# Relation stage of a graph network on groups of 11 tiles in four steps, edge dots moved to VectorE in layer 1, VectorE operands in PSUM

## The chip, the cores and the metric

The kernel runs on one core of a Trainium2 chip. The metric is the device time of one execution in microseconds, median over the runs, lower is better. The engines are TensorE (PE; its weight loads PEld), VectorE (DVE), ScalarE (ACT), GpSimd (POOL) and SyncE (SP); each has its own instruction stream, and they are ordered by semaphores alone.

## The reference

100000 nodes with 16 features x, 50000 edges sorted by dst, all float32. A layer norm and relu, four graph convolutions (16, 128, 128, 128, 16 features; normed weights, self loops of weight 2, relu between), added to x; then a layer norm and relu and a relation convolution with 90 types, added to x:

```python
def gcn(x, w, b):                      # layers 0 to 3
    return segment_sum(norm[:, None] * (x @ w)[src], dst) + b
h = relu(layernorm(x)); x = x + gcn_stack(h)
h = relu(layernorm(x))
W_rel = (w_comp @ V).reshape(90, 16, 16)
e = [h[src] @ Ws.T, he @ Ws.T, h[dst] @ Ws.T] @ Wa.T     # he: edge_attr, 16 features
msg = einsum('ei,eio->eo', h[src], W_rel[edge_type]) * e
x = x + segment_sum(msg, dst)
```

The middle part of e is the "edge dot" of every edge, he @ Ws.T with its third of Wa: 16 products and a sum.

## The kernel before

Nodes are held in 160 blocks of 625 (125 partitions x 5 columns). The edges of one block fit in three windows ("tiles") of 128 slots, so a stage goes through 160 blocks of three tiles. In layer 3 alone the edges of four blocks (a group, 40 in all) are covered by 11 tiles, and TILE_BLOCKS says which one or two blocks each tile touches: 19 pairs. For each tile POOL gathers 128 rows from device memory by an indirect DMA (`gather_blocks`, L1048; layer 3 L1647) with the indices that ACT copies (L1059). DVE or ACT makes a one-hot matrix of the slots' places, and PE multiplies it with the rows, which sums them by destination in PSUM. Each engine runs `step(t)` for t over the blocks, with `t.back(k)` for a block that is k behind; the first 8 steps (12 for SP in the wide layers) are written out, the rest stand in a loop of four blocks a turn. Row buffers are four blocks deep: POOL begins on block b when block b-4 has been used.

The stages, in time: setup (layer norm of x, lists of edges turned into per-slot scalars), degree (degrees by matmul with one-hots L736; POOL also computes all edge dots and gathers them by slot), layer 0 (`l_rowx` L1213, one-hots L1209, 16 features a row), layers 1 and 2 (wide: 128 features a row; one-hots L1502 for the columns; sums L1544; DVE's `l_post` L1517), layer 3 (placing L1683, sums L1756, `X` += L1702, and the second layer norm for four blocks at a time), relation ("rl").

In the wide layers SP's `load(b)` starts the own rows of block b in two parts (L141) and then the row of biases ("root", L1477) of block b-2, which lies in the one-hot's buffer as one more partition; the matmuls of a block need it. The one-hots have two buffers, so one-hot b waits for the sums of block b-2.

In the relation stage DVE compares the types of a block's slots with 90 columns (L1906), PE turns that (L1991) and multiplies it with W_rel, a 16 x 16 matrix for each slot, in `p_w` (L1999). DVE forms the products with the gathered rows (L1928), adds the two dots (L1932), reduces (L1934), scales (L1939) and places the messages by node column (`rl_msgx`, L1946, three tiles x 5 columns x 32); PE sums them (L1977) and adds X by an identity matmul (L1981). DVE takes the sums of the block before apart: the dst product (L1956) and its addition into X (L1963). The one-hot is made by ACT in two passes (L1887, L1893).

## Time and profile before

| | |
|---|---|
| median of 3 runs | 3371.3 us (3369.68 to 3373.31) |
| profiled execution | 3367.05 us, its span 3365.2 us |
| PE busy | 2586.0 us (77%) |
| POOL busy | 2406.0 us (71%), 2438 instructions |
| DVE busy | 2023.1 us (60%) |
| ACT busy | 1298.2 us (39%) |
| DMA moved | 321.35 MB, mean 95 GB/s |

Stages by the first gather: layer 0 starts at 248 us, layer 1 at 882, layer 2 at 1500, layer 3 at 2117, the relation stage at 2722. A share of busy time is a mean over stages; "issue" behind an idle time means that the engine waited for nothing that the profile shows.

### The profile page before, as it was taken

To read this page: it belongs to the slowest core of one execution; us is meant where nothing else is said; L and a number is where in the kernel's file an instruction comes from. 1 tells how busy PE (TensorE), PEld (TensorE's weight loads), DVE (VectorE), ACT (ScalarE), POOL (GpSimd) and SP (SyncE) were. 2 spreads that over 40 slices of the span, in tenths; PEclk is the share of its full clock that TensorE was granted. 3 is DMA by queue.
4 is the path that set the end of the run, shared out by engine and by line. 5 is a ranking of instruction groups with operands and counts; after the bars stand their busy time and mean duration, and the time that the engine had idled before them with its cause. 6 is when DMAs were issued, how large, how long until landed. Compare 5 with 4: busy or idle time off the path is not lost. (4 is left out here: it accounts for less than half of the span.)

```text
span 3365.2 us, 75469 instructions
## 1 busy us (share of the span) xinstructions
PE 2586.0 (77%) x17798; PEld 2407.3 (72%) x17798; DVE 2023.1 (60%) x4441; ACT 1298.2 (39%) x4134; POOL 2406.0 (71%) x2438
## 2 busy tenths in 40 slices
PE   1438888888799999989999999455555567777776
PEld 0437888888799899979999999455555556566565
DVE  7965554444466566554444444355555578888887
ACT  2204444444222222222222222445554435555555
POOL 1547777777577777767777777677777757777776
PEclk9999999999899999989999999555555579999999
DMA  6132333333587877865555555011111111111111
GB/s 112 42 88 69 91 93 89 94 92 90 141 229 220 220 228 222 226 184 149 149 151 147 149 149 142 13 19 17 18 18 18 18 15 18 16 16 18 16 16 17
DMA packets 282417, 321.35 MB, mean 95 GB/s; under 512 B 162534, under 2 KB 185420, under 8 KB 282299
## 3 DMA queue, kind: packets, MB, share of 16 engines
q1 hardware_dynamic: 179589, 187.64, 20.6%
q0 software_dynamic: 77200, 81.02, 13.1%
q10 hardware_dynamic: 25574, 52.09, 4.0%
q8 instruction: 20, 0.33, 0.0%
q14 instruction: 34, 0.28, 0.0%
HBM read 191.39 MB, written 129.92 MB: 95 GB/s over the span
## 5 line engine op out<-in xcount | busy, mean ns | idle before, releaser
L1048 POOL DMA_INDIRECT l_rows<-t,l_idx x960 | 912.5, 950 | 329.7 <-issue 270.2
L1502 DVE TENSOR_SCALAR l_oh<-l_nodes_by_column,l_scalars 127x365 f32<-127x365 f32 (+2 forms) x960 | 508.6, 584 | 555.8 <-PE l_p_sum L1544 546.1
L1544 PE MATMUL l_p_sum<-l_oh,l_rows 128*128 128x219 f32 (+5 forms) x3840 | 681.7, 326 | 45.2 <-DMA l_rows<-t,l_idx 37.8
L1544 PEld LDWEIGHTS l_p_sum<-l_oh,l_rows 128*128 128x128 f32 x3840 | 615.9, 191 | 101.4 <-issue 63.5
L1048 POOL DMA_INDIRECT rl_rows<-h_and_dot,rl_idx x480 | 484.8, 1010 | 173.9 <-issue 143.2
L1048 POOL DMA_INDIRECT l_rows<-y_narrow,l_idx x480 | 465.7, 970 | 146.3 <-issue 131.3
L1582 ACT ACTIVATE l_hiddenT<-l_p_sum 128x375 f32<-128x375 f32 (+1 forms) x640 | 241.5, 429 | 803.3 <-PE l_p_sum L1544 787.4
L1647 POOL DMA_INDIRECT l_rows<-y_narrow,l_idx x440 | 443.3, 1008 | 149.6 <-issue 133.7
L1756 PE MATMUL l_acc<-l_rowx,l_oh 128*125 128x80 f32 x1520 | 329.5, 417 | 266.3 <-DVE l_rowx L1683 266.3
L1756 PEld LDWEIGHTS l_acc<-l_rowx,l_oh 128*125 128x125 f32 x1520 | 322.2, 331 | 273.6 <-issue 273.6
L1554 PE MATMUL l_p_z<-W,l_hiddenT 128*125 128x128 f32 (+1 forms) x3200 | 393.7, 264 | 0.2
L1554 PEld LDWEIGHTS l_p_z<-W,l_hiddenT 128*125 128x125 f32 x3200 | 375.4, 189 | 0.4 <-issue 0.4
L1977 PE MATMUL rl_acc<-rl_msgx,rl_oh 128*125 128x160 f32 x960 | 203.2, 321 | 162.5 <-DVE rl_msgx L1946 162.5
L1977 PEld LDWEIGHTS rl_acc<-rl_msgx,rl_oh 128*125 128x125 f32 x960 | 140.5, 190 | 221.1 <-issue 220.8
L1537 PE MATMUL l_p_sum<-ident,l_own 125*128 125x125 f32 x1600 | 230.8, 275 | 21.8 <-DMA l_own<-t 21.8
L1999 PE MATMUL rl_p_w<-Wr,rl_typeT 90*128 90x256 f32 x960 | 237.3, 383 | 0.1
L1289 PE MATMUL l_acc<-l_rowx,l_oh 128*125 128x80 f32 x960 | 140.0, 284 | 114.7 <-DVE l_s L1256 82.1
L1213 DVE TENSOR_TENSOR l_rowx<-l_rows,l_scalars 128x240 f32<-128x240 f32 x160 | 65.8, 412 | 267.7 <-DMA l_rows<-y_narrow,l_idx 267.6
L1289 PEld LDWEIGHTS l_acc<-l_rowx,l_oh 128*125 128x125 f32 x960 | 123.3, 197 | 134.0 <-issue 133.1
L1325 PE MATMUL l_p_hidden<-l_sumT,W0x 85*128 85x125 f32 x1600 | 212.8, 281 | 0.0
L1336 PE MATMUL l_p_z<-W,l_hiddenT 128*125 128x128 f32 x1600 | 210.7, 281 | 1.6 <-DVE l_post L1278 1.4
L1537 PEld LDWEIGHTS l_p_sum<-ident,l_own 125*128 125x128 f32 x1600 | 189.5, 150 | 22.2 <-issue 22.2
(227 smaller groups left out, 3946.4 us busy)
## 6 DMA issues: line engine op xcount, KB each, us to landing
l_own<-t SPq DMA_DIRECT2D x320, 280.0 KB
t<-l_post SPq DMA_DIRECT2D x160, 280.0 KB
t<-l_post ACTq DMA_DIRECT2D x160, 280.0 KB
l_rows<-t,l_idx POOLq DMA_INDIRECT x960
l_rows<-y_narrow,l_idx POOLq DMA_INDIRECT x920, 2.4
l_own<-t SPq DMA_DIRECT2D x320, 32.5 KB
rl_rows<-h_and_dot,rl_idx POOLq DMA_INDIRECT x480, 2.4
h_and_dot<-l_h SPq DMA_DIRECT2D x40, 166.0 KB
```

The source lines that it names most:

```text
L1048: pool.indirect_dma_start(out=rows[:, b.slot, g, :], out_offset=None, in_=tab, in_offset=bass.IndirectOffsetOnAxis(ap=idx[:, b.slot, g:g + ...
L1289: mm = pe.matmul(acc[0:BP, t.par, 0:BC], oh[:, t.slot, g, :], rowx[:, t.par, g, :], start=g == 0, stop=g == G - 1)
L1325: mm = pe.matmul(p_hid[:, c * P:c * P + BP], W0x[:, c * H:(c + 1) * H], sumT[:, b.par, :], start=True, stop=True)
L1502: ins = dve.tensor_scalar(hot(b.par, g, 0, LIVE), nodes_cp[0:LIVE, :, lo // COLS:hi // COLS], sc[0:LIVE, b.slot, D0 + g:D0 + g + 1], sc[0: ...
L1537: pe.matmul(p_sum[:, b.par, k, at_c:at_c + BP], own[:, b.slot, c * H:(c + 1) * H], ident[0:BP, 0:BP], is_transpose=True, start=at_c == 0, ...
L1544: mm = pe.matmul(sum_bank(b.par, k, lo // COLS, hi // COLS), rows[:, b.slot, g, :], hot(b.par, g)[:, first:last, :], start=False, stop=g = ...
L1554: mm = pe.matmul(p_z[0:BP, b.par, c * F:(c + 1) * F], hidT[:, b.par, c, :], Wt[:, :], start=True, stop=True)
L1582: ins = act.activation(hidT[:, t.par, first:last, :], sum_bank(t.par, k), ACT.Relu, scale=2.0)
L1647: pool.indirect_dma_start(out=rows[:, r.slot, k, :], out_offset=None, in_=yn_tab, in_offset=bass.IndirectOffsetOnAxis(ap=idx[:, r.slot, k: ...
L1756: mm = pe.matmul(acc[0:BP, r.par, u, 0:BC], oh[:, r.par, at:at + BP], rowx[:, r.par, k, :], start=k == held[0], stop=k == held[-1])
L1977: mm = pe.matmul(acc[0:BP, b.par, 0:2 * BC], oh[:, b.slot, g, :], msgx[:, b.par, g, :, :].rearrange("p c f -> p (c f)"), start=g == 0, sto ...
L1999: mm = pe.matmul(p_w[:, b.par, g * C * C:(g + 1) * C * C], typT[:, b.par, g * P:(g + 1) * P], Wr[:, :], start=True, stop=True)
```

## The change

1. Setup and degree stage: the list of types is no longer gathered there, nor are the per-block scalars of the relation stage made; POOL no longer computes the edge dots, stores and gathers them.
2. Layer 0: the one-hot is made by three comparisons with one scalar per partition (125 columns each) instead of one over 375 columns.
3. Layer 1: DVE computes the edge dots in its first eight steps, one eighth (125 x 50 edges) in each, in place, behind the one-hot of its step. SP loads the attributes (two buffers, 400 KB each) behind own(b) and root(b-2), from the third on only when the dots two before are ready, and in step 11 waits for all dots, stores them and waits for the store.
4. Layer 3: the operands weights, s1, mean, inv and the three vectors lie in PSUM; the sums of a group take one bank; ACT stages the scalars in two copies. DVE builds the scalars of the relation stage for all groups, and POOL gathers types and edge dots by group (two list gathers), which PE turns and ACT copies.
5. Relation stage: a group of four blocks takes 11 tiles in four steps of 3, 3, 3 and 2. Types are compared by one tensor_scalar for each tile. The messages lie in a free part of `p_w`. The sums (19 matmuls a group) go to two banks, blocks 0 and 1 and blocks 2 and 3; X is no longer added by PE, and dst product, joining and addition to X are done by DVE once for two blocks. ACT makes the one-hot in place.

```diff
@@ setup @@
-                        for tile, tab in ((lanes_i[0], dst_tab), (lanes_w, w_tab), (lanes_i[1], src_tab),
-                                          (lanes_i[2], type_tab)):
+                        for tile, tab in ((lanes_i[0], dst_tab), (lanes_w, w_tab), (lanes_i[1], src_tab)):
...
@@ degree stage, gpsimd @@
-                        pool.wait_ge(s_vrel, 1)
-                        a3 = attr[:, :].rearrange("p (t f) -> p t f", f=C)
-                        for h in range(TP):
-                            pool.dma_start(attr[:, :], edge_attr.rearrange("(p t) f -> p (t f)", t=ET)
-                                           [:, h * TE * C:(h + 1) * TE * C]).then_inc(s_attr, 16)
-                            pool.wait_ge(s_attr, 16 * (h + 1))
-                            pool.tensor_tensor(a3, a3, v_rel[0:EP, C:2 * C].rearrange("p (a f) -> p a f", a=1)
-                                               .broadcast_to([EP, TE, C]), ALU.mult).then_inc(s_prod, 1)
...
-                        for q in range(NQ):
-                            pool.indirect_dma_start(
-                                out=lanes_te[:, q, :], out_offset=None, in_=te_tab.rearrange("(a e) -> a e", a=1),
-                                in_offset=bass.IndirectOffsetOnAxis(ap=begin_i[:, q:q + 1], axis=1)
-                                ).then_inc(s_tel, 16)
-                        pool.wait_ge(s_tel, 16 * NQ)
@@ layer 0, vector @@
-                            dve.tensor_tensor(
-                                oh[:, b.slot, :, :], nodes[:, 0:BP].rearrange("p (a n) -> p a n", a=1)
-                                .broadcast_to([P, G, BP]), spread(sc[:, b.slot, PN:PN + G], P, G, BP), ALU.is_equal)
+                            for g in range(G):
+                                dve.tensor_scalar(oh[:, b.slot, g, :], nodes[:, 0:BP], sc[:, b.slot, PN + g:PN + g + 1],
+                                                  ones[:, 0:1], ALU.is_equal, ALU.mult)
@@ layers 1 and 2, sync: load(b), after own(b) and root(b - 2) @@
+                            if not narrow and b.static and b.n < TP:
+                                if b.n >= 2:
+                                    sp.wait_ge(s_dot, b.n - 1)
+                                sp.dma_start(attr[:, b.par, :], edge_attr.rearrange("(p t) f -> p (t f)", t=ET)
+                                             [:, b.n * TE * C:(b.n + 1) * TE * C]).then_inc(s_attr[b.par], 16)
+                            if not narrow and b.static and b.n == TP + 3:
+                                sp.wait_ge(s_dot, TP)
+                                sp.dma_start(te_tab[0:E].rearrange("(p t) -> p t", t=ET), te_e[:, :]).then_inc(s_tes, 16)
+                                sp.wait_ge(s_tes, 16)
@@ layers 1 and 2, vector @@
+                        def edge_dots(h):
+                            a3 = attr[:, h % 2, :].rearrange("p (t f) -> p t f", f=C)
+                            dve.wait_ge(s_attr[h % 2], 16 * (h // 2 + 1))
+                            dve.tensor_tensor(a3, a3, v_rel[0:EP, C:2 * C].rearrange("p (a f) -> p a f", a=1)
+                                              .broadcast_to([EP, TE, C]), ALU.mult).then_inc(s_prod, 1)
+                            dve.wait_ge(s_prod, h + 1)
+                            dve.tensor_reduce(te_e[:, h * TE:(h + 1) * TE], a3, AX.X, ALU.add).then_inc(s_dot, 1)
+
                         def step(t):
                             if t.back(-2).has():
                                 onehot(t.back(-2))
+                            if not narrow and t.static and t.n < TP:
+                                edge_dots(t.n)
@@ layer 3: tiles in PSUM, lists @@
+            bank = ps(name + "_means_and_vectors", [P, 512], ph)
+            mean, vecs = bank[0:BP, 0:TN], bank[0:BP, TN:TN + 3 * C]
+            inv = ps(name + "_inv", [P, 512], ph)[0:BP, 0:TN]
+            cen, sq = [sb(name + "_" + k, [BP, TN, C], F32, ph)[:, :, :] for k in ("centred", "sq")]
+            return [mean, sb(name + "_var", [BP, TN], F32, ph), inv, cen, sq, vecs]
...
+            wts = ps("l3_weights", [P, 2, 512], ph)
-            s1 = sb("l3_s1", [BP, UNROLL, BC], F32, ph)
-            s2 = sb("l3_s2", [BP, UNROLL, BC], F32, ph)
+            own_sum = ps("l3_own_and_sum", [P, 512], ph)
+            s1 = own_sum[0:BP, 0:UNROLL * BC].rearrange("p (b g) -> p b g", g=BC)
...
+                        if r.static and r.n == 4:
+                            pool.wait_ge(s_gt, 1)
+                            group_lanes(lanes_tf, te_tab)
+
+                    def group_lanes(tile, tab):
+                        pool.indirect_dma_start(
+                            out=tile[:, :], out_offset=None, in_=tab.rearrange("(a e) -> a e", a=1),
+                            in_offset=bass.IndirectOffsetOnAxis(ap=begin_i[0:GROUPS, NQ:NQ + 1], axis=1)
+                            ).then_inc(s_gl, 16)
+                    group_lanes(lanes_t, type_tab)
...
+                            dve.tensor_scalar(scal_rg[:, :, :, MASK + j], col, float(j), covered_g[:, 0:1], ALU.is_equal,
+                                              ALU.mult)
...
-                                sc[:, r.slot, lo:hi, 1:SPG].rearrange("p k (c a) -> p k c a", a=1)
+                                wts[:, r.par, lo * COLS:hi * COLS].rearrange("p (k c a) -> p k c a", c=COLS, a=1)
...
-                        dve.tensor_tensor(own(X), own(X), s2[:, :, :], ALU.add).then_inc(s_x, 1)
+                        dve.tensor_tensor(own(X), own(X), s1, ALU.add).then_inc(s_x, 1)
@@ relation stage @@
+            TQ = tuple((lo, min(lo + G, GT)) for lo in range(0, GT, G))
+            HELD = [[k for k, (lo, n) in enumerate(TILE_BLOCKS) if lo <= u < lo + n] for u in range(UNROLL)]
...
+            def tiles_of(b):
+                lo, hi = TQ[b.slot]
+                return lo, hi, hi - lo
...
+            def msg(b):
+                lo, hi, n = tiles_of(b)
+                return p_w[:, b.par, WAY:WAY + n * 2 * C].rearrange("p (g k f) -> p g k f", g=n, k=2)
...
-                    gather_blocks(pool, h_tab, rows, idx, s_ix, s_g, s_m)
+                    def step(b):
+                        lo, hi, n = tiles_of(b)
+                        hold(pool, s_ix, b.n + 1)
+                        if b.from_(UNROLL):
+                            hold(pool, s_m, b.n - (UNROLL - 1))
+                        for g in range(n):
+                            pool.indirect_dma_start(
+                                out=rows[:, b.slot, g, :], out_offset=None, in_=h_tab,
+                                in_offset=bass.IndirectOffsetOnAxis(ap=idx[:, b.slot, g:g + 1], axis=0)
+                                ).then_inc(s_g[b.slot], 16)
+                    run_steps(pool, step)
...
+                        for g in range(n):
+                            ins = dve.tensor_scalar(typ[:, b.par, g, :], nodes[:, 0:R], sc[:, b.slot, g, TYPE:TYPE + 1],
+                                                    ones[:, 0:1], ALU.is_equal, ALU.mult)
+                        ins.then_inc(s_ty, 1)
...
-                            .broadcast_to([P, G, COLS, 2 * C]), ALU.mult).then_inc(s_m, 1)
+                            msgx[:, b.par, 0:n, :, :],
+                            p_w[:, b.par, WAY:WAY + n * 2 * C].rearrange("p (g a m) -> p g a m", g=n, a=1)
+                            .broadcast_to([P, n, COLS, 2 * C]),
+                            sc[:, b.slot, 0:n, MASK:MASK + COLS].rearrange("p g (c a) -> p g c a", a=1)
+                            .broadcast_to([P, n, COLS, 2 * C]), ALU.mult).then_inc(s_m, 1)
+
...
+                    def join_sums(b):
+                        a4, first = pair_of(b)
+                        dve.wait_ge(s_du, b.round * 2 + (1 + b.slot // 2))
+                        dve.tensor_tensor(a4[:, :, 0, :], a4[:, :, 0, :], d_u[:, :, :], ALU.add).then_inc(s_js, 1)
                     def finish(b):
-                        x3 = X[:, bass.ds(b.n * BC, BC)].rearrange("p (c f) -> p c f", f=C)
-                        a4 = acc[0:BP, b.par, 0:2 * BC].rearrange("p (c k f) -> p c k f", c=COLS, k=2)
-                        dve.wait_ge(s_du, b.n + 1)
-                        dve.tensor_tensor(x3, a4[:, :, 0, :], d_u[:, b.par, :, :], ALU.add).then_inc(s_f, 1)
-
+                        a4, first = pair_of(b)
+                        x3 = X[:, bass.ds(first * BC, 2 * BC)].rearrange("p (n f) -> p n f", f=C)
+                        dve.wait_ge(s_js, b.round * 2 + (1 + b.slot // 2))
+                        dve.tensor_tensor(x3, x3, a4[:, :, 0, :], ALU.add).then_inc(s_f, 1)
+
+                        b, o = t.back(2), t.back(3)
+                        ends = o.has() and o.slot % 2
+                        if b.has():
+                            products(b)
+                        if ends:
+                            add_sums(o)
+                        if b.has():
+                            messages(b)
+                        if ends:
+                            join_sums(o)
+                        if b.has():
+                            place(b)
+                        if ends:
+                            finish(o)
                     run_steps(dve, step, drain=3)
...
+                        for k in range(lo, hi):
+                            first, count = TILE_BLOCKS[k]
+                            for u in range(first, first + count):
+                                at = HOT_AT[k] - HOT_AT[lo] + (u - first) * BP
+                                mm = pe.matmul(acc[0:BP, u // 2, u % 2 * 2 * BC:(u % 2 + 1) * 2 * BC],
+                                               oh[:, b.slot, at:at + BP],
+                                               msgx[:, b.par, k - lo, :, :].rearrange("p c f -> p (c f)"),
+                                               start=u % 2 == 0 and k == HELD[u][0], stop=u % 2 == 1 and k == HELD[u][-1])
...
-                                hold(pe, s_pr, b.n - 1)
+                                hold(pe, s_m, b.n - 1)
```

How the instructions stand. SP in layer 1, before, for two blocks: own rows (L141, two parts), then the bias row of two blocks earlier (L1477).

```order
L141 DMA l_own<-own_wide 112x640 [waits l1_block_summed]
L141 DMA l_own<-own_wide 13x640
L1477 DMA l_oh<-half_roots 1x625 [waits l1_block_summed]
L141 DMA l_own<-own_wide 112x640 [waits l1_block_summed]
L141 DMA l_own<-own_wide 13x640
L1477 DMA l_oh<-half_roots 1x625 [waits l1_block_summed]
```

SP in layer 1 after, for two blocks: the load of the attributes (L1440) stands behind each bias row (L1434), with a wait for DVE's dots.

```order
L141 DMA l_own<-t 112x640 [waits l1_block_summed]
L141 DMA l_own<-t 13x640
L1434 DMA l_oh<-half_roots 1x625 [waits l1_block_summed]
L1440 DMA l_attr<-in_edge_attr 125x800 [waits l1_edge_dots_ready]
L141 DMA l_own<-t 112x640 [waits l1_block_summed]
L141 DMA l_own<-t 13x640
L1434 DMA l_oh<-half_roots 1x625 [waits l1_block_summed]
L1440 DMA l_attr<-in_edge_attr 125x800 [waits l1_edge_dots_ready]
```

What moved: each later own and bias row now comes behind a wait for the edge dots of two blocks earlier.

DVE in layer 1 after, one step: one-hots (L1468), then the products and sums of the edge dots, then l_post (L1493).

```order
L1468 TENSOR_SCALAR l_oh<-l_nodes_by_column,l_scalars 127x5x73 [waits l1_block_summed,l1_scalars_staged]
L1468 TENSOR_SCALAR l_oh<-l_nodes_by_column,l_scalars 127x475
L1468 TENSOR_SCALAR l_oh<-l_nodes_by_column,l_scalars 127x5x52
L1477 TENSOR_TENSOR l_attr<-l_attr,v_rel 125x800 [waits l1_attributes_loaded0]
L1480 TENSOR_REDUCE l_edge_dot<-l_attr 125x50 [waits l1_edge_products]
L1493 TENSOR_TENSOR l_post<-l_p_z,scal 125x640 [waits l1_product]
```

Before, one-hots and l_post followed each other with nothing between; the two instructions on `l_attr` are new.

DVE in one step of the relation stage, before:

```order
L1906 TENSOR_TENSOR rl_type<-nodes,rl_scalars 128x270
L1928 TENSOR_TENSOR rl_prod<-rl_p_w,rl_rows 128x768
L1932 TENSOR_TENSOR rl_coef<-rl_rows,rl_scalars 128x3
L1934 TENSOR_REDUCE rl_msg<-rl_prod 128x3x16
L1956 TENSOR_TENSOR rl_d_times_sum<-rl_acc,scal_rel 125x80
L1939 TENSOR_TENSOR rl_msg<-rl_msg,rl_coef 128x3x16
L1963 TENSOR_TENSOR X<-rl_acc,rl_d_times_sum 125x80
L1946 TENSOR_TENSOR rl_msgx<-rl_msg,rl_scalars 128x480
```

And after, in the step that ends a pair of blocks:

```order
L1969 TENSOR_SCALAR rl_type<-nodes,rl_scalars,ones 128x90 x3
L1977 TENSOR_TENSOR rl_prod<-rl_p_w,rl_rows 128x768
L1981 TENSOR_TENSOR rl_coef<-rl_rows,rl_scalars 128x3
L1984 TENSOR_REDUCE rl_p_w<-rl_prod 128x3x16
L2012 TENSOR_TENSOR rl_d_times_sum<-rl_acc,dst_dots 125x160
L1990 TENSOR_TENSOR rl_p_w<-rl_p_w,rl_coef 128x3x16
L2019 TENSOR_TENSOR rl_acc<-rl_acc,rl_d_times_sum 125x10x16
L1998 TENSOR_TENSOR rl_msgx<-rl_p_w,rl_scalars 128x480
L2025 TENSOR_TENSOR X<-X,rl_acc 125x160
```

The single comparison became three, the message and the placing's first operand moved to `p_w`, and dst product, joining and addition take 160 columns, every second step.

## Rows read from the trace of the kernel before

**Rows 1.** The page's first line.
```profile
span 3365.2 us, 75469 instructions
```

**Rows 2.** Groups of POOL, layers 0, 1, 3, relation: count | busy us, mean ns | idle.
```profile
L1048 POOL DMA_INDIRECT l_rows<-y_narrow,l_idx x480 | 465.7, 970 | 146.3 <-issue 131.3 <-DVE l_rowx L1213 11.0 <-ACT l_idx L1059 4.0
...
L1048 POOL DMA_INDIRECT l_rows<-t,l_idx x480 | 456.6, 951 | 168.5 <-issue 134.1 <-ACT l_idx L1059 34.1 <-PE l_p_sum L1544 0.3
...
L1647 POOL DMA_INDIRECT l_rows<-y_narrow,l_idx x440 | 443.3, 1008 | 149.6 <-issue 133.7 <-ACT l_idx L1768 15.8
...
L1048 POOL DMA_INDIRECT rl_rows<-h_and_dot,rl_idx x480 | 484.8, 1010 | 173.9 <-issue 143.2 <-ACT rl_idx L1059 28.0 <-DVE rl_msgx L1946 2.7
```

**Rows 3.** The gathers of the relation stage: duration ns min/median/max, first and last start.
```profile
L1048 POOL DMA_INDIRECT rl_rows<-h_and_dot,rl_idx x480: 944/947/1405, 2722.4 to 3352.1; - x160
```

**Rows 4.** Timeline of POOL in the relation stage: start us, duration us.
```profile
3004.69 0.99 POOL L1048 DMA_INDIRECT rl_rows<-h_and_dot,rl_idx  x1 [0.30 <-issue]
3005.98 0.94 POOL L1048 DMA_INDIRECT rl_rows<-h_and_dot,rl_idx  x1 [0.30 <-issue]
3007.23 1.40 POOL L1048 DMA_INDIRECT rl_rows<-h_and_dot,rl_idx  x1 [0.30 <-issue]
```

**Rows 5.** Timeline of DVE there, one block.
```profile
3004.42 0.44 DVE L1906 TENSOR_TENSOR rl_type<-nodes,rl_scalars 128x270 f32<-128x270 f32 x1 [1.19 <-ACT rl_scalars L1870]
3004.77 0.95 DVE L1928 TENSOR_TENSOR rl_prod<-rl_p_w,rl_rows 128x768 f32<-128x768 f32 x1
3005.64 0.15 DVE L1932 TENSOR_TENSOR rl_coef<-rl_rows,rl_scalars 128x3 f32<-128x3 f32 x1
3005.76 0.95 DVE L1934 TENSOR_REDUCE rl_msg<-rl_prod 128x48 f32<-128x768 f32 x1
3006.63 0.23 DVE L1956 TENSOR_TENSOR rl_d_times_sum<-rl_acc,scal_rel 125x80 f32<-125x80 f32 x1
3006.78 0.20 DVE L1939 TENSOR_TENSOR rl_msg<-rl_msg,rl_coef 128x48 f32<-128x48 f32 x1
3007.00 0.24 DVE L1963 TENSOR_TENSOR X<-rl_acc,rl_d_times_sum 125x80 f32 x1
3007.16 0.65 DVE L1946 TENSOR_TENSOR rl_msgx<-rl_msg,rl_scalars 128x480 f32<-128x480 f32 x1
```

**Rows 6.** Groups of DVE with shapes apart.
```profile
L1502 DVE TENSOR_SCALAR l_oh<-l_nodes_by_column,l_scalars 127x260 f32<-127x260 f32 x320 | 151.6, 474 | 0.0
...
L1209 DVE TENSOR_TENSOR l_oh<-nodes,l_scalars 128x375 f32<-128x375 f32 x160 | 86.6, 541 | 13.8 <-ACT l_scalars L1346 13.8
...
L736 DVE TENSOR_TENSOR dg_oh<-dg_nodes,dg_rows_of_slots 128x1500 bf16<-128x1500 bf16 x40 | 81.5, 2062 | 7.6 <-PE dg_acc L795 6.3 <-DVE half_root L771 0.3
...
L1213 DVE TENSOR_TENSOR l_rowx<-l_rows,l_scalars 128x240 f32<-128x240 f32 x160 | 65.8, 412 | 267.7 <-DMA l_rows<-y_narrow,l_idx 267.6
...
L822 DVE TENSOR_SCALAR l_mean<-l_mean 125x20 f32<-125x20 f32 x40 | 9.3, 233 | 1.4
```

**Rows 7.** Timeline of DVE near the degree stage's end.
```profile
212.32 1.72 DVE L736 TENSOR_TENSOR dg_oh<-dg_nodes,dg_rows_of_slots 128x1500 bf16<-128x1500 bf16 x1 [0.39 <-PE dg_acc L795]
```

**Rows 8.** Timeline of DVE, POOL, SP and PE at layer 1's start.
```profile
894.88 1.81 DVE L1502 TENSOR_SCALAR l_oh<-l_nodes_by_column,l_scalars 127x365 f32<-127x365 f32 x3 [7.37 <-PE l_p_sum L1544]
...
896.85 0.95 POOL L1048 DMA_INDIRECT l_rows<-t,l_idx  x1 [0.30 <-issue]
...
897.72 0.75 SPq L141 DMA_DIRECT2D l_own<-t  x2
897.80 1.52 DVE L1502 TENSOR_SCALAR l_oh<-l_nodes_by_column,l_scalars 127x365 f32<-127x365 f32 x3 [1.11 <-PE l_p_sum L1544]
...
898.52 0.25 SPq L1477 DMA_DIRECT2D l_oh<-half_roots  x1
...
899.17 2.06 PE L1544 MATMUL l_p_sum<-l_oh,l_rows 128*128 128x219 f32 x12
```

**Rows 9.** Windows of layer 1 and the relation stage: busy us, clock, DMA share, GB/s.
```profile
900.00:960.00 60.00, 59.07 (x437) 56.05 (x436) 37.04 (x65) 17.40 (x64) 45.38 (x49) 1.00 0.81 219
2740.00:3352.00 612.00, 454.06 (x2647) 375.58 (x2648) 522.07 (x1243) 359.64 (x1090) 470.38 (x465) 1.00 0.13 17
```

**Rows 10.** Timeline of DVE at the relation stage's end.
```profile
3355.09 0.96 DVE L1928 TENSOR_TENSOR rl_prod<-rl_p_w,rl_rows 128x768 f32<-128x768 f32 x1 [1.15 <-DMA rl_rows<-h_and_dot,rl_idx]
```

296 lines of the change are left out of this document (150 added, 146 removed).

## The prediction

> **What bounds the kernel now.** I read the page's span first [rows 1], then POOL's groups of instructions stage by stage. POOL issues one gather after another, 480 in each of layers 0, 1 and 2, 440 in layer 3 and 480 in the relation stage, and what ends the idle time ahead of them is almost only its own issue [rows 2]. An undisturbed gather takes 0.94 us and the next follows 0.30 us later, so 1.25 us each [rows 4]. 2360 gathers are 2950 us of the 3365, so the kernel is the chain of POOL's gathers with the setup, the degree stage and the changes of stage around it. The reader is to see two things. First, the mean of a gather differs by stage: 951 ns in layers 1 and 2, 970 in layer 0, 1008 and 1010 in layer 3 and the relation stage [rows 2]. Over 945 ns that is 480 x 25 = 12 us, 440 x 63 = 28 us and 480 x 65 = 31 us of stretched gathers. Second, what stretches them: the gather of 1.40 us runs from 3007.23 to 3008.63, and DVE's placing of the messages (two operands in SBUF) from 3007.16 to 3007.81; the gather ends 0.82 us after it, nearly a whole gather [rows 4, 5]. The 0.99 one beside two operands read from p_w in PSUM or from one tile is barely stretched.
>
> The profiled execution took 3367.05 us (span 3365.2), 4.3 us under the median of 3371.3. I sum against the profiled one and add 4.3 at the end. About 0.2% (7 us) is what a measurement of this kernel tells from no change.
>
> **Setup and degree stage.** The edge dots leave POOL and the mask products leave ACT; one of four lists of gathers goes. The chain to the first gather of layer 0 goes through DVE's one-hots, which in this stage wait little (7.6 us over 40). They average 2062 ns, but 1720 in the end of the stage when POOL has finished its dots [rows 6, 7]. Without POOL's arithmetic beside them: 40 x 0.34 = 13.7 us. Bounds: 0, if another engine takes the place, and 15. I take **-12**. The setup's removed work ran beside the layer norm of x on DVE: 0, at most -3.
>
> **Layer 0.** One comparison over 375 columns (541 ns) becomes three scalar ones over 125. Tensor-scalar work took 233 ns for 20 columns and 474 for 260 [rows 6], so about 1.0 ns a column and 340 ns for 125; issued back to back, each costs some 0.08 less (below). DVE gets 0.3 us more a block, hidden by its 267.7 us / 160 = 1.7 us wait for gathered rows [rows 6]. The comparison with two SBUF tensors was one of two that stretched gathers; of the 12 us I give back 7 (bounds 0 and -10): **-7**.
>
> **Layer 1, the start.** Here the order of the issues decides. SP now issues, in each step, own rows of block b, the bias row (root) of block b-2, then waits until edge dots b-2 are done and loads attributes b. The wait comes after root b-2 but ahead of root b-1, and group b-1 of the matmuls needs that root. Edge dots b-2 in turn stand in DVE's queue behind one-hot b, which waits for the sums of block b-2. So the sums of block c-1 release one-hot c+1, the dots c-1, SP, root c, and only then the sums of block c: a closed ring, seven times, where before root c waited only for sums c-2. One turn of the ring: three one-hots 1.52 us [rows 8]; product 125x800 and reduction, by the relation stage's 128x768 at 0.87 from start to start [rows 5], 0.95 each and 0.1 of waits = 2.0; SP's issues, attributes (estimated 0.4 from the others), own 0.75, root 0.25 [rows 8] = 1.4; landing of the root behind 400 + 312 KB, at the 219 GB/s this phase moves [rows 9] 3.3 us and some 0.5 fixed = 3.8; twelve matmuls 2.06 [rows 8]. Sum 10.8 us; with the landing at 2.0 (that of a lone gather, whose data came 2.0 us after its end: 3353.1 to 3355.1 [rows 3, 10]) it is 9.0, with 5 us 12. A turn of the undisturbed chain is 3.75 (three gathers). POOL has a lead of four blocks of row buffers, but at the start this is small: the sums of block 0 ended at 894.88 and POOL began on block 4 at 896.85 [rows 8], 1.97 of slack. Six turns (roots 1 to 6; the seventh dots hold only attributes) lose 6 x (10.8 - 3.75) = 42; the first load of attributes ahead of the first root adds 2, the store of all dots, which SP waits for before it goes on, about 2 more, later index copies 1; the slack takes back 2: **+45** (bounds 6 x 5.25 - 2 = +30 and +58). PE and DVE never make this up, as POOL is the bound and cannot go faster than 1.25.
>
> **Layer 2** has no edit: 0.
>
> **Layer 3.** The operands of its placing and of the layer norm's sums go to PSUM, so instructions with two operands in SBUF remain only in the squares. Of 28 us of stretch I leave 6; two gathers of lists add 2.5 us: -22 + 2.5 = **-19**. Bounds: 0, if the stretch comes from something other than the place of the operand, and -25. The masks of the relation stage, five products of 440 columns on DVE (3 us by [rows 6]), lie ahead of the first placing and POOL leads by four groups of 14 us there.
>
> **Relation stage.** Before, from the first gather (2722.4) to the end (3365.2) 642.8 us [rows 1, 3]: 480 x 1.25 = 600, 31 of stretch, 12 from the last gather's end. After: 440 x 1.25 = 550, 3 of stretch left, 12 at the end: 565. But DVE, busy for 522.07 of 612 us [rows 9], has less room than that. Start to start, one block took comparison 0.35, product 0.87, coefficient 0.12, reduction 0.87, dst product 0.15, message 0.22, addition 0.16, placing 0.65 = 3.39 [rows 5], a group of four 13.6. After, a group has 11 type comparisons of 90 columns: by 1.0 ns a column 303 ns, 0.22 from start to start; without the 0.08 saved, and with a little more, 0.34. I take 0.265: 2.9 (before 1.4). Products and reductions follow 11 of 12 tiles: 3.2 and 3.2, with 0.25 of waits in the two steps that no longer have a dst product between reduction and message; coefficients 0.5; messages 0.75; placing 2.1 (masks and messages shorter by a twelfth, 0.58 for three tiles' 480, some less from PSUM); two dst products, two joinings, two additions of 160 columns 1.4. Sum **14.1** (13.8 to 14.9). 40 groups are 564 against POOL's 553, so DVE becomes the bound. 6 us lie ahead of its first product, 6 behind its last step, 4 I allow for its waits: 580, **-63** (POOL-bound 565, -78; with 14.9 us 612, -31). PE has 454 of 612 busy [rows 9] and goes from 40 to 41 matmuls a group; ACT 360 and its work falls a little: neither decides.
>
> By the page "VectorE: DVE Perf Modes", section "The TRN2 errata — SBUF-src ops pay a fixed extra latency per instruction" of the Trainium skill, an instruction that reads PSUM has 62 cycles more of fixed time than one that reads SBUF, 65 ns at its 0.96 GHz; for messages and placings, eight a group, that would make 0.5 us a group and 21 us in all. The trace does not bear it out in size: the product from PSUM and the reduction from SBUF, both over 768 columns, take 0.95 and 0.95 [rows 5].
>
> **Sum.** -12 - 7 + 45 - 19 - 63 = -56: 3311 profiled, **3315** as a median.
>
> **Rivals.** (A) *No ring in layer 1*: the attributes land early, roots come in time, because another wait is the last. Then 3315 - 45 = **3270**. For it: POOL's lead is four blocks. Against: the slack at the start is 1.97 us [rows 8] and the order is fixed. Chance 0.12. (B) *DVE dearer in the relation stage*: 15.1 to 15.7 us a group (comparisons at 0.34 from start to start, the 0.12 wait between dependents in every pair): +40 to +60, **3350 to 3375**. At 15.7 a group the whole gain is gone, and the kernel is slower beyond it. Against: the equal 0.95s. 0.07. (C) *PSUM operands do not free POOL*: stretch stays, layer 3 at +2.5 and the relation stage at 550 + 28 + 12 = 590: 3315 + 22 + 10 = **3347**. For it: the reading engine still writes SBUF. Against: products from PSUM beside short gathers [rows 4, 5]. 0.08. (D) *Scalar comparisons hold POOL* for their whole length, ending on the slower side: 440 comparisons of 0.30 us in the relation stage (+132) and 480 of 0.34 in layer 0 (+163), 3315 + 295 - the parts of the -7 = about **3600**; if half of each overlaps the issue gap, 3450. It turns the forecast to slower from 0.13 us a comparison on. For it: "SBUF — State Buffer", section "Who interferes with whom", of the Trainium skill says that a tensor_scalar in a two-port mode takes the ports shared with GpSimd for the whole instruction. Against: in layer 1 three such instructions a block (1.52 us of 3.75) run beside gathers of mean 951 [rows 2, 8]. 0.05.
>
> **Chances and range.** Forecast case (3285 to 3345) 0.68. Out of the range I leave D (0.05), the upper B (0.05) and a few hundredths at each tail: **3266 to 3352**, the forecast's own range 3285 to 3345. Faster by over 0.2%: all but D and the top of B, 0.88; within 0.2%: 0.04, from B; slower 0.08.
>
> **What would show it.** Between 895 and 965 us of the new profile, PE waiting for the root row seven times, about 11 us apart, with POOL idle 40 us in wait for PE's sums, then 1.25 again. Gathers of layer 3 at mean 955 and of the relation stage below 950, POOL waiting there for DVE's placing 0.3 us a group; DVE's group 14.1 us long. One-hots of the degree stage at 1720. The forecast is wrong if the first 35 us of layer 1 show no such waits (then 3270), or if comparisons exceed 0.4 us or hold gathers.

## The result, and the profile after

The changed kernel takes 3349.25 us (median of 5 runs, 3346.8 to 3353.01) against 3373.31 us (5 runs, 3369.68 to 3386.92): a ratio of 0.9922, 95% interval 0.9899 to 0.9945, so 0.8% faster: 24 us between the medians, 26 by the ratio. Of all the runs reported below one, of the kernel with the later store, took 3377.85 us in a slower state with a granted clock of 0.79 in place of 0.89, and is left out.

The profiled execution took 3352.4 us, its span 3350.6: 14.6 us less than the span of [rows 1]. The runs of before reach higher than its profiled one, so the medians stand further apart than the two traces. The forecast was 3315: its range (3266 to 3352) holds the time, but 24 to 26 us were gained where 56 were forecast.

The gathers of POOL, stage by stage, are what to read against [rows 2]. First, the groups in the new trace (count | busy us, mean ns | idle before):

```profile
L998 POOL DMA_INDIRECT l_rows<-y_narrow,l_idx x480 | 457.4, 953 | 146.3 <-issue 131.7 <-DVE l_rowx L1163 8.2 <-ACT l_idx L1009 6.4
```

```profile
L998 POOL DMA_INDIRECT l_rows<-t,l_idx x480 | 457.7, 954 | 248.2 <-issue 138.8 <-ACT l_idx L1009 108.4 <-PE l_p_sum L1520 1.0
```

```profile
L1634 POOL DMA_INDIRECT l_rows<-y_narrow,l_idx x440 | 419.2, 953 | 134.1 <-issue 134.1
...
L1894 POOL DMA_INDIRECT rl_rows<-h_and_dot,rl_idx x440 | 415.5, 944 | 188.2 <-issue 122.4 <-DVE rl_msgx L1998 37.7 <-ACT rl_idx L1917 28.1
```

Layer 0 fell from a mean of 970 ns to 953, layer 3 from 1008 to 953, the relation stage from 1010 to 944. But layer 1 has 248.2 us of idle time before its gathers, where [rows 2] has 168.5. First and last start of the gathers, by layer, and of the relation stage (durations in ns: min/median/max):

```profile
L998 POOL DMA_INDIRECT l_rows<-t,l_idx x480: 939/944/1583, 858.1 to 1540.5; - x160
```

```profile
L998 POOL DMA_INDIRECT l_rows<-t,l_idx x480: 940/944/1087, 1557.3 to 2160.5; - x160
L1634 POOL DMA_INDIRECT l_rows<-y_narrow,l_idx x440: 940/944/1397, 2178.0 to 2731.2; - x147
```

```profile
L1894 POOL DMA_INDIRECT rl_rows<-h_and_dot,rl_idx x440: 938/944/1009, 2760.2 to 3335.0; - x147
```

From these starts (and 232.2 for the first gather of layer 0), with 0.95 us for the last gather, rounded:

| part | before, us | after, us | difference | forecast |
|---|---|---|---|---|
| up to layer 0's first gather | 247.6 | 232.2 | -15.4 | -12 |
| layer 0, first to last gather | 611.7 | 603.4 | -8.3 | -7 |
| layer 1 | 602.6 | 683.4 | +80.8 | +45 |
| layer 2 | 601.7 | 604.1 | +2.4 | 0 |
| layer 3 | 577.0 | 554.2 | -22.8 | -19 |
| relation stage, first gather to end | 642.8 | 590.4 | -52.4 | -63 |
| the four changes of stage | 81.7 | 83.0 | +1.3 | 0 |

The one-hots of the degree stage, 2062 ns in [rows 6], take 1718:

```profile
L690 DVE TENSOR_TENSOR dg_oh<-dg_nodes,dg_rows_of_slots 128x1500 bf16<-128x1500 bf16 x40 | 68.3, 1718 | 11.4 <-PE dg_acc L749 10.8 <-DVE half_root L725 0.3
```

Where layer 1 lost it. The timeline from 892 to 909 us, DVE, SP's issues (SPq), POOL and PE, one turn of the ring:

```profile
892.02 1.52 DVE L1468 TENSOR_SCALAR l_oh<-l_nodes_by_column,l_scalars 127x365 f32<-127x365 f32 x3 [11.60 <-PE l_p_sum L1520]
...
893.47 0.97 DVE L1477 TENSOR_TENSOR l_attr<-l_attr,v_rel 125x800 f32<-125x800 f32 x1
...
894.48 0.99 DVE L1480 TENSOR_REDUCE l_edge_dot<-l_attr 125x50 f32<-125x800 f32 x1
...
895.49 0.26 SPq L1440 DMA_DIRECT2D l_attr<-in_edge_attr  x1
...
895.79 0.78 SPq L141 DMA_DIRECT2D l_own<-t  x2
896.62 0.25 SPq L1434 DMA_DIRECT2D l_oh<-half_roots  x1
...
902.27 4.04 PE L1520 MATMUL l_p_sum<-l_oh,l_rows 128*128 128x219 f32 x12 [7.66 <-DMA l_oh<-half_roots]
...
906.42 1.53 DVE L1468 TENSOR_SCALAR l_oh<-l_nodes_by_column,l_scalars 127x365 f32<-127x365 f32 x3 [10.23 <-PE l_p_sum L1520]
...
908.72 0.94 POOL L998 DMA_INDIRECT l_rows<-t,l_idx  x1 [10.97 <-ACT l_idx L1009]
```

The chain is the one that the prediction drew: one-hots at 892.02, dots from 893.47 to 895.47, then SP, which had waited for them, issues attributes, own rows and the bias row (896.62 to 896.87). The row lands at 902.27, 5.4 us later (up to 6.7 in the other turns, 6.0 on average), and the twelve matmuls that waited for it take 4.04 us. In [rows 8] the same twelve took 2.06. The sums start at 872.83, 887.87, 902.27, 917.70, 932.34, 947.16 and 962.88: six turns of 15.0 us, and POOL waits about 11 us in each. Over its usual 0.30 us, POOL's waits in the layer sum to 79.8 us: 5.6 behind the 12th gather, 66.5 in the six turns, 4.6 behind the 42nd, where SP has just stopped for the store of the dots, and 3 in small ones. Who PE waited for, from 856 to 1000 us (us in total, times, longest), and four windows with the columns of [rows 9] (the landing, the twelve matmuls, the ring over 60 us, the relation stage):

```profile
PE l_p_sum L1520 <- DMA l_oh<-half_roots: 67.0, 8, 10.4
```

```profile
895.50:902.30 6.80, 0.03 (x1) 0.06 (x1) 0.70 (x1) 0.00 (x0) 1.89 (x2) 0.64 0.48 135
902.27:906.31 4.04, 4.04 (x13) 3.71 (x14) 0.00 (x0) 0.00 (x0) 0.00 (x0) 0.50 0.00 0
890.00:950.00 60.00, 26.06 (x111) 23.78 (x111) 16.54 (x24) 4.07 (x16) 12.00 (x12) 0.64 0.27 78
2780.00:3330.00 550.00, 452.70 (x2693) 393.15 (x2692) 532.74 (x1404) 368.68 (x1024) 395.75 (x420) 0.99 0.15 18
```

Over the ring PE is busy for 26 of 60 us instead of 59, the granted clock has a mean of 0.64 instead of 1.00, and 78 GB/s move instead of 219. That mean counts the parts of the turn in which nothing loads; from the issue of the attributes to the landing of the row it is 135 GB/s. While the twelve matmuls run the granted clock is 0.50, its half level (1.2 GHz), after 8 to 10 us in which PE idled.

The relation stage, DVE's timeline from 3002 to 3008 us, a step without a dst product and the beginning of one with it:

```profile
3002.26 0.95 DVE L1977 TENSOR_TENSOR rl_prod<-rl_p_w,rl_rows 128x768 f32<-128x768 f32 x1
3003.12 0.15 DVE L1981 TENSOR_TENSOR rl_coef<-rl_rows,rl_scalars 128x3 f32<-128x3 f32 x1
3003.24 0.96 DVE L1984 TENSOR_REDUCE rl_p_w<-rl_prod 128x48 f32<-128x768 f32 x1
3004.24 0.22 DVE L1990 TENSOR_TENSOR rl_p_w<-rl_p_w,rl_coef 128x48 f32<-128x48 f32 x1
3004.56 0.66 DVE L1998 TENSOR_TENSOR rl_msgx<-rl_p_w,rl_scalars 128x480 f32<-128x480 f32 x1
3005.14 0.80 DVE L1969 TENSOR_SCALAR rl_type<-nodes,rl_scalars,ones 128x90 f32<-128x90 f32 x3
3005.86 0.95 DVE L1977 TENSOR_TENSOR rl_prod<-rl_p_w,rl_rows 128x768 f32<-128x768 f32 x1
...
3006.84 0.96 DVE L1984 TENSOR_REDUCE rl_p_w<-rl_prod 128x48 f32<-128x768 f32 x1
3007.83 0.33 DVE L2012 TENSOR_TENSOR rl_d_times_sum<-rl_acc,dst_dots 125x160 f32<-125x160 f32 x1
```

Three comparisons take 0.72 us from start to start (3005.14 to 3005.86), 0.24 each. The reduction is followed by the message only after 1.00 us and this by the placing after 0.32, where [rows 5] has a dst product in between. In 14.39 us (dst product at 3000.40 and again at 3014.79) DVE goes through a group, and it is busy for 532.74 of 550 us.

### The profile page after: what moved, and what is told of

Read it like the earlier page. It is cut to its first block and busy times, and to the rows that moved or that the text cites. A ratio compares the mean times of both kernels' runs of the same rounds, so it can differ in the third digit from the quotient of the medians.

```text
span 3350.6 us, 76070 instructions
## 1 busy us (share of the span) xinstructions
PE 2611.5 (78%) x17928; PEld 2451.0 (73%) x17928; DVE 2099.0 (63%) x4984; ACT 1317.3 (39%) x4128; POOL 2223.6 (66%) x2347
## 3 DMA queue, kind: packets, MB, share of 16 engines
q0 software_dynamic: 75120, 76.93, 14.3%
## 5 line engine op out<-in xcount | busy, mean ns | idle before, releaser
L1468 DVE TENSOR_SCALAR l_oh<-l_nodes_by_column,l_scalars 127x365 f32<-127x365 f32 (+2 forms) x960 | 513.1, 589 | 617.1 <-PE l_p_sum L1520 608.4
L1520 PE MATMUL l_p_sum<-l_oh,l_rows 128*128 128x219 f32 (+5 forms) x3840 | 696.2, 331 | 106.1 <-DMA l_oh<-half_roots 70.1
L1520 PEld LDWEIGHTS l_p_sum<-l_oh,l_rows 128*128 128x128 f32 x3840 | 628.0, 195 | 164.7 <-issue 125.4
L998 POOL DMA_INDIRECT l_rows<-y_narrow,l_idx x480 | 457.4, 953 | 146.3 <-issue 131.7
L1894 POOL DMA_INDIRECT rl_rows<-h_and_dot,rl_idx x440 | 415.5, 944 | 188.2 <-issue 122.4
L1634 POOL DMA_INDIRECT l_rows<-y_narrow,l_idx x440 | 419.2, 953 | 134.1 <-issue 134.1
L1530 PE MATMUL l_p_z<-W,l_hiddenT 128*125 128x128 f32 (+1 forms) x3200 | 400.9, 267 | 0.2
L1530 PEld LDWEIGHTS l_p_z<-W,l_hiddenT 128*125 128x125 f32 x3200 | 382.8, 192 | 0.4 <-issue 0.4
L2058 PEld LDWEIGHTS rl_acc<-rl_msgx,rl_oh 128*125 128x125 f32 x1520 | 217.3, 190 | 146.7 <-issue 144.2
L2058 PE MATMUL rl_acc<-rl_msgx,rl_oh 128*125 128x160 f32 x1520 | 245.1, 308 | 101.1 <-DVE X L2025 58.3
L2082 PE MATMUL rl_p_w<-Wr,rl_typeT 90*128 90x256 f32 x880 | 220.4, 384 | 0.0
```

The source lines that it names most:

```text
L998: pool.indirect_dma_start(out=rows[:, b.slot, g, :], out_offset=None, in_=tab, in_offset=bass.IndirectOffsetOnAxis(ap=idx[:, b.slot, g:g + ...
L1468: ins = dve.tensor_scalar(hot(b.par, g, 0, LIVE), nodes_cp[0:LIVE, :, lo // COLS:hi // COLS], sc[0:LIVE, b.slot, D0 + g:D0 + g + 1], sc[0: ...
L1520: mm = pe.matmul(sum_bank(b.par, k, lo // COLS, hi // COLS), rows[:, b.slot, g, :], hot(b.par, g)[:, first:last, :], start=False, stop=g = ...
L1530: mm = pe.matmul(p_z[0:BP, b.par, c * F:(c + 1) * F], hidT[:, b.par, c, :], Wt[:, :], start=True, stop=True)
L1634: pool.indirect_dma_start(out=rows[:, r.slot, k, :], out_offset=None, in_=yn_tab, in_offset=bass.IndirectOffsetOnAxis(ap=idx[:, r.slot, k: ...
L1894: pool.indirect_dma_start(out=rows[:, b.slot, g, :], out_offset=None, in_=h_tab, in_offset=bass.IndirectOffsetOnAxis(ap=idx[:, b.slot, g:g ...
```

## The experiments

All times by stage are from the first gather's start to the last one's end of the run's own trace, as in the table. Ratios are to runs of the kernel before on the same chip. The small loads, the two runs with extra matmuls and the three edits undone alone are one execution each, so only their traces are read, and no total. In the traces of kernels with the same layer 0, or the same layer 3, layer 0 takes 603.0 to 605.8 us and layer 3 553.3 to 554.4.

**Is it the ring? Four buffers, and no dots.** Four attribute buffers instead of two:

```diff
-attr = sb(name + "_attr", [EP, 2, TE * C], F32, ph)
+attr = sb(name + "_attr", [EP, UNROLL, TE * C], F32, ph)
-                                if b.n >= 2:
-                                    sp.wait_ge(s_dot, b.n - 1)
+                                if b.n >= UNROLL:
+                                    sp.wait_ge(s_dot, b.n - (UNROLL - 1))
```

> The changed kernel with four attribute buffers in layer 1 in place of two: SP waits for the dots of four blocks earlier, so a bias row no longer stands behind dots that need the sums of the block before. Nothing is left out. Ring theory (the closed chain sums, one-hot, dots, attributes, bias row, sums costs the 81 us that layer 1 grew by, 602.6 to 683.4 us from first to last gather): layer 1 takes 602 to 615 us, the whole 68 to 80 us less than the changed kernel, about 3275. Rival, amount of work (3.2 MB of attributes in the queue of the bias rows, 16 more DVE instructions): layer 1 stays above 650 us, since the bytes and instructions are the same.

Without the dots:

```diff
-                                sp.wait_ge(s_dot, TP)          # before the store
+                                sp.wait_ge(s_dot, 1)           # memset of te_e done
-                            if not narrow and t.static and t.n < TP:
-                                edge_dots(t.n)
```

(and the loads of the attributes are gone; zeros are stored for the dots, so that part of the result is left out).

> The changed kernel without the edge dots of layer 1: neither the loads of the attributes nor the products and sums; zeros are stored in their place, so the edge part of the coefficient is left out of the result. It gives the price of the dots where they stand. Both theories: layer 1 at 603 to 612 us, total about 3270. The ring theory further says that the kernel with four buffers is within 8 us of this one; the work theory that it stays 50 us or more above.

```profile
L998 POOL DMA_INDIRECT l_rows<-t,l_idx x480: 939/944/1681, 859.5 to 1482.3; - x160
```

```profile
L998 POOL DMA_INDIRECT l_rows<-t,l_idx x480: 940/944/1098, 857.5 to 1459.5; - x160
```

Four buffers: 3290.66 us, ratio to the kernel before 0.9746 (0.9728 to 0.9764). Layer 1 takes 623.8 us. No dots: 3269.21, 0.9687 (0.9670 to 0.9703), layer 1 at 603.0. So 60 of the 81 us were the closed ring, since bytes and instructions are the same with four buffers, and 21 are left that have another cause. I had expected at most 8, and the layer at 602 to 615. The work theory, which wanted 650 us or more, is out as the main cause.

**What a turn is made of.** Loads of 16 values in place of 800 from the third on, so that six of the eight parts of the dots are made of old data:

```diff
-sp.dma_start(attr[:, b.par, :], ... [:, b.n * TE * C:(b.n + 1) * TE * C])
+sp.dma_start(attr[:, b.par, 0:(TE * C if b.n < 2 else C)], ... (TE * C if b.n < 2 else C)])
```

> The changed kernel with loads of 16 instead of 800 values a partition from the third load of attributes on, the waits and instructions unchanged (the dots of parts 2 to 7 are made of old data, so that part of the computation is left out). It takes the bytes out of the landing of the bias row. If the bytes ahead in the queue (712 KB) are what makes it land 6.1 us after its issue, the landing falls to 2.5 to 4 us and a turn of the ring from 15.0 to 11.5 to 13 us; if the queue's fixed time is, the turn stays within 0.7 us of 15.0.

```profile
882.57 3.61 PE L1520 MATMUL l_p_sum<-l_oh,l_rows 128*128 128x219 f32 x12 [6.67 <-DMA l_oh<-half_roots]
...
893.36 4.05 PE L1520 MATMUL l_p_sum<-l_oh,l_rows 128*128 128x219 f32 x12 [5.53 <-DMA l_oh<-half_roots]
...
904.81 4.04 PE L1520 MATMUL l_p_sum<-l_oh,l_rows 128*128 128x219 f32 x12 [4.81 <-DMA l_oh<-half_roots]
```

The turn is 11.3 us (871.24 to 938.97 in six), 3.7 less, and the row lands 2.3 to 2.7 us after its issue in place of 5.4 to 6.7. The bytes of the attributes in the queue ahead of the bias row are thus a quarter of the turn. The expectation's range was 11.5 to 13, so it is a little below; that the bytes matter is borne out.

Extra matmuls while PE waits, eight and then sixteen:

```diff
+                            if not narrow and b.static and 1 <= b.n < 7:
+                                for _ in range(8):       # 16 in the second
+                                    pe.matmul(p_sum[:, b.par, 1, 256:512], ident[:, :], nodes[:, 0:256], start=False, stop=False)
                             hold(pe, s_rt[b.par], (b.round2 + 1) * 16)
```

> The changed kernel with eight extra matmuls of 256 columns (into unread columns) ahead of the wait for the bias row in blocks 1 to 6 of layer 1; they end before the row lands. If the twelve matmuls take 4.04 us there instead of 2.06 because PE had idled and its clock had fallen, they come back to 2.1 to 3 us and a turn goes from 15.0 to 13 to 14 us. If they are slow for what they read (rows that just landed), they stay at 4.0 and the turn at 15.0.

> As the kernel with eight extra matmuls, with sixteen ahead of the wait for the bias row: there the extra work ended 4 to 7 us before the row landed and the sums still took 4.04 us, so that run said nothing. These take 7.2 us and end within 4 us of the landing. Clock theory: the twelve matmuls of some of the blocks 1 to 6 come back to 2.1 to 3 us. Data theory: 4.0 in all of them.

```profile
896.07 3.62 PE L1519 MATMUL l_p_sum<-nodes,ident 128*128 128x256 f32 x16
903.81 4.05 PE L1523 MATMUL l_p_sum<-l_oh,l_rows 128*128 128x219 f32 x12 [4.12 <-DMA l_oh<-half_roots]
```

```profile
895.74 7.08 PE L1519 MATMUL l_p_sum<-nodes,ident 128*128 128x256 f32 x32
905.18 2.13 PE L1523 MATMUL l_p_sum<-l_oh,l_rows 128*128 128x219 f32 x12 [2.36 <-DMA l_oh<-half_roots]
...
918.45 2.13 PE L1523 MATMUL l_p_sum<-l_oh,l_rows 128*128 128x219 f32 x12 [2.58 <-DMA l_oh<-half_roots]
```

```profile
905.18:907.31 2.13, 2.13 (x14) 2.03 (x15) 0.00 (x0) 0.00 (x0) 0.00 (x0) 1.00 0.00 0
...
931.81:935.32 3.51, 3.51 (x14) 3.18 (x15) 0.00 (x0) 0.00 (x0) 0.00 (x0) 0.60 0.00 0
```

With eight, the expected 2.1 to 3 us did not come: PE idled 4.1 to 7.1 us behind them (the bracket), the granted clock of the sums at 903.81 was 0.50 again, and they took 4.05. So this run does not tell the two theories apart. With sixteen it idled 2.2 to 3.3 us, and in four of the six blocks (905.18, 918.45 and two later ones) the same twelve matmuls took 2.13 us at a granted clock of 1.00; one turn was 13.3 us (905.18 to 918.45), the six 14.1 on average. In the other two they took 3.61 (at 890.65) and 3.51 us (at 931.81), and there the granted clock was 0.58 and 0.60. So it is the clock and not the data: all of them read rows that had just landed, and the time follows the granted clock. What exactly keeps the clock up is not settled here, as both kinds of block followed much the same idling.

**What the last 21 us are.** The dots in layer 2 with four buffers:

```diff
-                            if not narrow and b.static and b.n < TP:
+                            if narrow and b.static and b.n < TP:
```

(and so in the other three places).

> The changed kernel with four attribute buffers and with the edge dots in layer 2, whose rows are read but whose output is narrow, instead of layer 1. The stages move 150 GB/s there against 219. Theory (what is left of the dots' cost with four buffers, 21 us, is attributes ahead of bias rows in a full queue): layer 1 at 603 us, layer 2 at 604 to 612 us against 602, total 3272 to 3280. Rival (a stage whose PE and POOL are both full loses whatever is late at its start, at any traffic): layer 2 takes 615 to 623 us, total as with four buffers in layer 1, 3290.

```profile
L998 POOL DMA_INDIRECT l_rows<-t,l_idx x480: 940/945/1690, 1476.9 to 2097.7; - x160
```

3289.4 us, ratio 0.9744 (0.9713 to 0.9775): layer 2 takes 621.8 us and layer 1 603. My theory fell: the same 20 us are lost at 150 GB/s, so a full queue in steady state is not the cause. The rival stands: POOL has nearly no slack in such a stage (1.97 us at layer 1's start, [rows 8]), and what is late at its start stays lost. Next, the store's wait moved off, and the loads moved back:

```diff
-                            if narrow and b.static and b.n == TP + 3:
+                            if narrow and b.static and b.n == TP + 6:
                                 sp.wait_ge(s_dot, TP)
                                 sp.dma_start(te_tab[0:E]..., te_e[:, :]).then_inc(s_tes, 16)
-                                sp.wait_ge(s_tes, 16)      # now at the stage's end
```

> The kernel with the dots in layer 2, with the store of all dots in SP's step 14 in place of 11 and waited for only at the stage's end. If the wait for the store is a cost of its own, POOL's wait of 4.8 us at its 41st gather of the stage goes and the stage falls from 622 (619 and 618 in its sisters) to 612 to 616 us, 4 to 7 us in all. If the stage's lateness is all from the attributes at the start, it stays at 618 to 622.

```diff
+                            a = b.back(3)
-                            if narrow and b.static and b.n < TP:
+                            if narrow and b.static and 0 <= a.n < TP:      # loads a, not b
-                            if narrow and t.static and t.n < TP:
-                                edge_dots(t.n)
+                            if narrow and t.static and 2 <= t.n < TP + 2:
+                                edge_dots(t.n - 2)
```

> The same, and each load of attributes three steps of SP later and the dots two steps of DVE later, so that no attributes stand ahead of the first two bias rows. If these (three loads, 1.2 MB) are the 5.8 us by which the first sums are late, POOL's first wait (12th gather, 5 to 6 us) goes too and the stage takes 601 to 607 us, the whole 3268 to 3275. If bias rows later in the queue are what matters, only 2 to 3 us come back.

```profile
L998 POOL DMA_INDIRECT l_rows<-t,l_idx x480: 940/945/1681, 1477.8 to 2090.1; - x160
```

```profile
L998 POOL DMA_INDIRECT l_rows<-t,l_idx x480: 939/945/1553, 1476.4 to 2088.0; - x160
```

Store later: layer 2 from 621.8 to 613.2 us, the whole at 3284.51 (median of three runs), ratio 0.9719 (0.9688 to 0.9751). In its two sisters with other comparisons of types the stage had taken 619.1 and 618.2, so SP's stop for the store was 5 to 9 us of the 21. The edit took away two things at once, the wait for dots that were not ready and the wait for the landing. And the stop costs nothing by itself: in the kernel without the dots SP stops for the same store, and POOL never waits.

```profile
894.50 0.29 SPq L1439 DMA_DIRECT2D edge_dot<-l_edge_dot  x1
900.77 0.85 SPq L141 DMA_DIRECT2D l_own<-t  x2
```

It costs where the stage is late already. Loads later: 3274.84, 0.9692 (0.9667 to 0.9717). But the stage takes 612.6 us, no less than 613.2: the wait behind the 12th gather is gone, others of 1.5 to 2.9 us came behind the 24th to 36th. My expectation of 601 to 607 missed. Most of its lower total comes from the relation stage, where the gathers took 568.7 us instead of 575.0, with nothing changed in it. That the attributes at the start alone make the lateness isn't shown; some 10 us stay open.

**The relation stage: DVE's comparisons, and its waits.**

```diff
-                        for g in range(n):
-                            ins = dve.tensor_scalar(typ[:, b.par, g, :], nodes[:, 0:R], sc[...], ones[:, 0:1], ...)
+                        dve.tensor_tensor(typ[:, b.par, 0:n, :], nodes[:, 0:R]..., sc[:, b.slot, 0:n, TYPE:TYPE + 1]..., ALU.is_equal)
```

> The changed kernel with one comparison of types for a step (tensor_tensor, up to 270 columns) in the relation stage, as before the change, in place of two or three scalar ones. Theory (DVE bounds the relation stage at 14.4 us a group, of which eleven comparisons take 11 x 0.24 = 2.6): DVE needs 4 x 0.35 = 1.4, so 13.1 us, POOL bounds at 13.75 and the stage is 20 to 27 us shorter, the whole about 3325. Rival (the stage does not go by DVE's work but by the waits between PE and DVE, or the comparison with two operands in SBUF stretches a gather each, 160 x 0.35 = 56 us): no gain over 5 us, or a loss up to 30.

```profile
L1894 POOL DMA_INDIRECT rl_rows<-h_and_dot,rl_idx x440: 940/947/1199, 2760.6 to 3321.4; - x147
...
  issue: 101.8, 330
  DVE rl_msgx L1997: 32.6, 107
```

3337.56 us, ratio 0.9873 (0.9857 to 0.9890). From the first gather to the end the stage takes 575.1 us, 15.3 less; the gathers wait 1 us in all instead of 26 and are stretched by 11 instead of 0 us (max 1199 ns instead of 1009). So DVE was the bound, and POOL is now, at a price: each comparison of two SBUF operands stretches a gather by 0.07 us on average. The gain was 15 of 20 to 27 expected, because of the stretch, which my own theory had left out (the rival had it, at 0.35 us each).

```diff
+                        late = b.has() and not ends
-                        if t.has():
+                        if t.has() and not late:
                             operands(t)
                         if b.has():
                             products(b)
+                        if t.has() and late:
+                            operands(t)
```

> The dots in layer 2 and the scalar comparisons of types kept, but in the steps with no dst product they stand between the reduction and the message, where DVE waits for its own result 0.13 and again 0.20 us. If these waits are what made a group 14.4 us instead of the forecast 14.1, a group falls to 13.8 or 14.1 and the relation stage from 590 to 572 to 582 us, with no stretched gathers: 8 to 18 us under the kernel with the dots in layer 2 alone. Rival: the types are then late for PE and ACT, p_w comes late, and nothing is gained or 10 us lost.

Who DVE waited for in the stage (us in total, times, longest):

```profile
DVE rl_prod L1977 <- PE rl_p_w L2085: 53.9, 80, 4.0
```

3323.79 us, ratio 0.9843 (0.9812 to 0.9874), 34 us over the kernel with the dots in layer 2. The rival was right, and more than it said: with five of a group's eleven comparisons two microseconds later, PE and ACT bring `p_w` late, DVE waits 53.9 us for it, and a group takes 15.3 us.

**The terms that came true.** Weights of layer 3's placing back in SBUF, layer 0's comparison over two SBUF operands again, POOL's arithmetic again in the degree stage:

```diff
-            wts = ps("l3_weights", [P, 2, 512], ph)
+            wts = sb("l3_weights", [P, 2, GT * COLS], F32, ph)
```

> The changed kernel with the weights of layer 3's placing in SBUF instead of PSUM; the other operands stay in PSUM. Theory (a DVE instruction with two inputs in SBUF keeps a gather from ending): the 80 placings stretch gathers again and the mean gather of layer 3 rises from 953 to 975 to 985 ns, layer 3 from 554 to 564 to 569 us. Rival (the gain of layer 3 came from elsewhere, the shorter sums and one bank for each group): the mean stays below 960.

```diff
-                            for g in range(G):
-                                dve.tensor_scalar(oh[:, b.slot, g, :], nodes[:, 0:BP], sc[...], ones[:, 0:1], ...)
+                            dve.tensor_tensor(oh[:, b.slot, :, :], nodes[:, 0:BP]..., spread(sc[...], P, G, BP), ALU.is_equal)
```

> The changed kernel with layer 0's one-hot made by one comparison of two SBUF operands over 375 columns again. Theory (two inputs in SBUF stretch gathers, a comparison with one tensor and a scalar does not): gathers of layer 0 back from 953 to 966 to 972 ns mean, layer 0 from 603 to 610 to 612 us. Rival (scalar comparisons hold POOL too, only shorter): the mean changes by less than 5 ns.

```diff
+                        for h in range(TP):      # loads, one product and four sums of POOL each
+                            pool.dma_start(attr[:, :], edge_attr...)
+                            pool.tensor_tensor(a3, a3, v_rel..., ALU.mult)
```

> The changed kernel with POOL's arithmetic of the edge dots (loads, products, sums) put back in the degree stage; its results are unused. Theory (POOL's arithmetic slowed DVE's one-hots there): the one-hots go from 1718 back to 2000 to 2100 ns and the first gather of layer 0 from 232 to 242 to 249 us. Rival (the 15 us came from the lists and scalars that the setup no longer makes): one-hots stay under 1750 ns and the first gather under 236 us.

```profile
L1634 POOL DMA_INDIRECT l_rows<-y_narrow,l_idx x440 | 428.0, 973 | 134.1 <-issue 134.1
```

```profile
L998 POOL DMA_INDIRECT l_rows<-y_narrow,l_idx x480 | 467.5, 974 | 146.3 <-issue 132.9 <-DVE l_rowx L1163 7.6 <-ACT l_idx L1009 5.8
```

```profile
L711 DVE TENSOR_TENSOR dg_oh<-dg_nodes,dg_rows_of_slots 128x1500 bf16<-128x1500 bf16 x40 | 83.6, 2117 | 8.6 <-PE dg_acc L770 8.2 <-DVE half_root L746 0.3
```

Layer 3's gathers: 973 ns against 953, the stage at 563.0 us against 554.2. Layer 0's: 974 against 953, the stage 613.6 against 603.4. The degree stage's one-hots: 2117 ns against 1718, and layer 0's first gather at 252.4 us against 232.2. Each edit gives back, undone alone, 9, 10 and 20 us. The last one goes past its mark: 252.4 is 4.8 us later than in the kernel before (247.6) and above the expected 242 to 249, and its one-hots are slower than the 2062 ns of [rows 6]. So it shows that POOL's arithmetic slows them, and not that it was worth all of 20 us there.

**Put together.** The dots in layer 2 with one comparison of types, without and with the later store and loads:

> The same with one comparison of types for a step: the two savings are in different stages and should add: 11 to 15 us under the kernel with the dots in layer 2 alone (the comparison saved 14 us of gather chain in the run by itself).

> The same with one comparison of types for a step: 11 to 15 us less than the kernel before it in this list, 3255 to 3262, the best version that the experiments point to; by adding up 2950 - 50 us of gathers and the stages around them the floor is near 3245.

3275.34 us, ratio 0.9701 (0.9668 to 0.9733), 14 us under the dots in layer 2 alone, as expected. And 3267.23 us, ratio 0.9663 (0.9638 to 0.9687): 3.4% under the kernel before, and the fastest of all that compute everything. It is 8 us under the kernel before it, not 11 to 15, as that one's relation stage had been short already.

## Why the prediction was wrong

Its mechanism held where the runs tested it; what failed is the size of the step on layer 1, with a smaller miss in the relation stage. That the range still held the time was luck: its upper end came from other rivals, and a ring of this size stands in none of them, nor in the bounds for layer 1 (+30 to +58, measured +80.8).

*The bound.* POOL's chain, as forecast, up to the relation stage. The differences of POOL's chain by stage sum to the difference of the spans, and each stage's share comes from its gathers' stretch or from waits.

*Degree stage and layer 0.* Forecast -12 and -7, measured -15.4 and -8.3. The one-hots came down to 1718 ns, as in [rows 7], and rose again with POOL's arithmetic.

*Layer 1, the step that failed.* "Landing of the root 3.8 us" and "twelve matmuls 2.06" made a turn of 10.8 us; it was 15.0. The landing took 5.4 to 6.7 us, 6.0 on average: I divided 712 KB by the 219 GB/s of a stage in steady state, but while the row was on its way 135 GB/s moved, by which the same bytes take an estimated 5.3 us. The matmuls took 4.04, since I took their time from a window in which PE was busy for 59.07 of 60 us, for a ring in which it idles two thirds. The trace of before had the right row, after a wait at this layer's own start:

```profile
890.73 4.05 PE L1544 MATMUL l_p_sum<-l_oh,l_rows 128*128 128x219 f32 x12 [3.91 <-DMA l_rows<-t,l_idx]
```

I had not used it. Six turns by 4.2 us are 25 of the 36 us that were missed. Most of the rest is lateness outside the ring: 5.6 us of waiting behind the 12th gather, where the forecast had 2 for the first load and gave them back as slack, 4.6 at the store against 2, and 3 in small waits against 1. Of the ring itself, the order was the cause, as forecast: four buffers opened it and took back 60 us.

*Layer 3.* Forecast -19, measured -22.8. That the operand's place is a cause is shown for the placing: with its weights back in SBUF 20 of the 55 ns returned (1008, 953, 973). For the other operands, and so for most of the stretch, it is only argued.

*Relation stage.* Forecast -63, measured -52.4. DVE became the bound, with 14.4 us a group, not 14.1. A part of this is a slip in the sum: the terms that the prediction lists add up to 14.3, as the 0.25 of waits behind two reductions, which came (1.00 from reduction to message, where 0.87 is the length without a wait), is named but not added. With it the stage would have been forecast at 588 us, -55. Against 14.3, the comparisons were cheaper (11 x 0.24 against 11 x 0.265, -0.3), the messages dearer in the two steps without a dst product (0.32 from message to placing, +0.1 a group), and short delays of DVE, as at 3007.83 (the dst product 0.99 behind the reduction instead of 0.87), add some 0.25. Forty groups of 14.39 are 576 us, and start and end 15 us, where I had 564 and 16. Rival B went in this direction, but not to its 15.1. Of the 31 us of stretch before, the comparison of types with two SBUF operands brought back 11; which of the moved operands freed the rest isn't tested. The page "VectorE: DVE Perf Modes" of the Trainium skill, section "The TRN2 errata — SBUF-src ops pay a fixed extra latency per instruction", gives an instruction that reads PSUM 62 cycles more, an estimated 65 ns; here the placing took 650 ns from PSUM (0.65 in the timeline) and 649 from SBUF before, so the runs do not show it.

*The other rivals.* A (no ring) is refuted by layer 1, and C (PSUM frees nothing) by the gathers' 953 and 944 ns and the 973 with the weights back in SBUF. D (scalar comparisons hold POOL) is refuted: beside 440 of them the gathers' mean is 944 ns. For two SBUF operands the page "SBUF — State Buffer" of the Trainium skill, section "Who interferes with whom", says that such a DVE instruction contends with GpSimd where that reads SBUF; here the trace agrees: 970 to 974 ns with them in layer 0, 953 without.

## What to carry to other kernels

When a wait is added to a queue, write down the whole ring that it closes, and price every member at the state in which the ring leaves the machine: here PE idled 8 to 10 us a turn and had the half clock, and loads that were started once a turn moved 135 GB/s until they had landed, not 219. In these stages, whose bound has 2 us of slack, nothing that was late at the start was made up, so a side job belongs where its loads, its store and its waits stand behind what the chain needs, or its buffers must be as deep as the chain's own. Where GpSimd bounds, look at what DVE reads: one operand in PSUM, or a scalar in place of a second one in SBUF, was worth 9 to 10 us of a stage here.

## What the runs showed that I had not expected

The relation stage of the same code took its gathers in 568.7 to 570.1 us in three traces (without the dots, with layer 0's comparison, with later loads) and in 573.8 to 577.6 in the others, though nothing in it differs; what decides this isn't settled. And moving five of a group's eleven comparisons by two microseconds within a step of DVE, with no work added, lengthened a group from 14.4 to 15.3 us.
